# Route stage of a mixture-of-experts layer: modulation products moved behind the placement products on TensorE

## The diff under test

The call of `mod.products(pe)` in TensorE's program of `route` goes from behind the logits to behind the placement products.

```diff
             last.then_inc(gated, 1)
-            mod.products(pe)
-
             def gate_up(n):
                 f, c = n % KT, n // KT
                 if n >= 2:
...
                     last = pe.matmul(where[:, i, :], (earlier if j == i else ones_bf)[:], chosen[:, j, :],
                                      start=(j == 0), stop=(j == i))
             last.then_inc(placed, 1)
+            mod.products(pe)
             for n in range(2, KT * CHUNKS):
                 gate_up(n)
             pe.wait_ge(hid_done, KT * CHUNKS)
```

## What the kernel has to compute

```python
def _gate(x, gate_w, gate_bias):
    scores = jax.nn.sigmoid(x @ gate_w.T)
    sc = scores + gate_bias
    grp = sc.reshape(n, G, E // G)                          # 4 groups of 8 experts
    group_scores = jax.lax.top_k(grp, 2)[0].sum(-1)
    _, gidx = jax.lax.top_k(group_scores, TG)               # the best 2 groups
    ...
    _, topk_idx = jax.lax.top_k(tmp, K)                     # the best 4 experts
    topk_w = jnp.take_along_axis(scores, topk_idx, axis=1)
    return (topk_idx, topk_w / (topk_w.sum(-1, keepdims=True) + 1e-20) * SCALE)

def _moe(x, topk_idx, topk_w, w1, w2, w3):
    flat_e = topk_idx.reshape(-1)
    oh = jax.nn.one_hot(flat_e, E, dtype=jnp.int32)
    pos = (jnp.cumsum(oh, axis=0) * oh).sum(-1) - 1         # place in the expert's list
    keep = pos < CAP
    slot = jnp.where(keep, pos, CAP)
    buf = jnp.zeros((E, CAP, H), x.dtype).at[flat_e, slot].set(x_rep, mode='drop')
    h = jax.nn.silu(jnp.einsum('ech,ehf->ecf', buf, w1)) * jnp.einsum('ech,ehf->ecf', buf, w3)
    ob = jnp.einsum('ecf,efh->ech', h, w2)
    ...
    return (y.reshape(n, K, H) * topk_w[:, :, None]).sum(1)

shared = jax.nn.silu(x @ shared_gate) * (x @ shared_up) @ shared_down
return (out + shared).reshape(b, s, h)
```

## Where the time went without the edit

| | before |
|---|---|
| median of 3 runs | 1570.13 us |
| the profiled execution's own time | 1572.59 us |
| its span in the profile | 1570.9 us |
| mean granted TensorE clock | 0.923 |
| TensorE (PE) busy | 1337.2 us, 85% |
| VectorE (DVE) busy | 1010.5 us, 64% |
| ScalarE (ACT) busy | 776.2 us, 49% |
| GpSimd (POOL) busy | 286.6 us, 18% |

### Profiler output for the unedited kernel

How to read it: one execution, slowest core, us unless ns; L and a number is a source line. 1 busy time by engine, 2 the same in 40 slices (tenths; PEclk the granted TensorE clock), 3 DMA queues, 4 the chain that set the end, 5 groups by cost and what they waited for, 6 DMA issues and landing times. The chain is left out here.

```text
span 1570.9 us, 24752 instructions
## 1 busy us (share of the span) xinstructions
PE 1337.2 (85%) x8628; PEld 1115.3 (71%) x8628; DVE 1010.5 (64%) x2239; ACT 776.2 (49%) x1852; POOL 286.6 (18%) x448
## 2 busy tenths in 40 slices
PE   5999999999999755218999999999889899799426
PEld 4898998999998623107888888888766466688215
DVE  4577677677677552256787778777744388644784
ACT  3566566566565213125666666666441365521621
POOL 2211111111010163754223112221100000000000
PEclk9999999999999677659999999999979999999858
DMA  5000000000000534111000000001110200000000
GB/s 198 14 15 14 15 15 14 15 14 15 8 1 23 229 144 145 58 41 62 8 1 25 8 8 19 7 1 61 41 61 0 91 1 1 15 0 1 28 0 27
DMA packets 18250, 56.79 MB, mean 36 GB/s; under 512 B 4058, under 2 KB 7978, under 8 KB 16976
## 3 DMA queue, kind: packets, MB, share of 16 engines
q1 hardware_dynamic: 13136, 49.01, 8.8%
q0 software_dynamic: 3840, 5.14, 1.1%
q10 hardware_dynamic: 1152, 1.05, 0.2%
HBM read 51.10 MB, written 9.44 MB: 39 GB/s over the span
## 5 line engine op out<-in xcount | busy, mean ns | idle before, releaser
L530 PE MATMUL acc<-pt,v 128*128 128x256 f32 (+1 forms) x960 | 140.8, 288 | 1.8 <-DVE att L789 1.8
L500 PE MATMUL acc<-k,q 128*128 128x512 f32 (+3 forms) x576 | 124.7, 343 | 0.0
L530 PEld LDWEIGHTS acc<-pt,v 128*128 128x128 f32 x960 | 121.8, 190 | 2.1 <-DVE att L789 2.1
L647 ACT ACTIVATE pt<-acc 128x512 fp32r<-128x512 f32 (+1 forms) x192 | 87.2, 489 | 72.4 <-PE acc L513 70.4
L181 ACT ACTIVATE ht<-acc,modc 128x128 f32<-128x128 f32 x128 | 49.1, 454 | 144.7 <-PE acc L171 143.4
L1675 ACT ACTIVATE wmod<-acc,nmax 128x128 f32<-128x128 f32 (+5 forms) x96 | 69.3, 722 | 94.6 <-DVE nmax L1848 94.6
L156 POOL TENSOR_TENSOR rstd<-veps,half_neg 128x1 f32<-128x1 f32 x64 | 36.4, 570 | 432.1 <-DVE veps L150 432.0
L635 ACT ACTIVATE ht<-acc,nmax 128x128 f32<-128x128 f32 (+7 forms) x128 | 95.1, 743 | 38.3 <-DVE nmax L767 35.6
L480 PE MATMUL acc<-h_part,qk_part 128*128 128x512 f32 x384 | 103.2, 406 | 4.9 <-DVE h_part L805 4.9
L500 PEld LDWEIGHTS acc<-k,q 128*128 128x128 f32 x576 | 96.4, 190 | 12.6
L777 DVE TENSOR_TENSOR pt<-acc,pt 128x512 fp32r<-128x512 f32 (+1 forms) x192 | 99.6, 547 | 8.2 <-ACT pt L647 8.2
(11 more groups left out here) (394 smaller groups left out, 3250.6 us busy)
## 6 DMA issues: line engine op xcount, KB each, us to landing
wmod<-in_wmod SPq DMA_DIRECT2D x4, 1536.0 KB, 6.7
wexp<-in_l_wexp SPq DMA_DIRECT2D x8, 768.0 KB, 19.4
arena<-in_l_wo SPq DMA_DIRECT2D x2, 2048.0 KB, 11.1
picked<-in_l_wexp SPq DMA_DIRECT2D x5, 768.0 KB, 11.2
early<-in_l_wqk SPq DMA_DIRECT2D x14, 257.0 KB, 2.6
arena<-in_arena SPq DMA_DIRECT2D x1, 3072.0 KB, 12.7
arena<-in_arena SPq DMA_DIRECT2D x1, 2310.0 KB, 8.3
wlast<-in_l_wexp SPq DMA_DIRECT2D x3, 768.0 KB, 9.3
```

Source lines behind the costliest of these rows:

```text
L500: pe.matmul(S[u % 2][:, c:e], q[b][mq][:, i * P:i * P + P], k[b][mk][:, c:e], start=(mq + mk == 0), stop=(mq == 1 and e < n))
L530: last = pe.matmul(V[:, at:], v[h % 3][mv][:, j, :], pt[d % 2][mp][:, j, at:], start=(j + mv + mp == 0), stop=(mv == 1 and j == 2 * a + 1))
L647: act.activation(pt[d % 2][0][:, 4 * c:4 * c + m, u % 2 * P:u % 2 * P + P], T[at % 2][:, 0:m * P].rearrange("p (t d) -> p t d", t=m), ACT. ...
```

## A guess before measuring

TensorE's queue order, not its load, was taken to bound the route stage; the placement ending between 547.2 and 548.6 instead of 553.2 saves 4.6 to 6.0 us, likeliest 5.5, giving 1564.6 us, range 1562.2 to 1567.0.

## Measured

About level: a run takes 0.38% less time than it did.

| | before | after |
|---|---|---|
| median | 1570.13 us (1569.14 to 1571.34, 5 runs) | 1563.82 us (1562.87 to 1566.61, 5 runs) |
| ratio, 95% interval | | 0.9962 (0.9947 to 0.9976) |
| the profiled execution's own time | 1572.59 us | 1566.61 us |
| its span | 1570.9 us | 1564.9 us |
| mean granted TensorE clock | 0.923 | 0.92 |

The account below looks back on a forecast made before the run.

Parts of the forecast that it names:

- two of its terms: In the route stage: gate and up products needing some 13.7 us, and a placement of 1.1 us, about twice that at half clock.
- first gate and up pair: On TensorE right behind the logits: starts at about 532.8, needs some 13.7 us at half clock, ends at about 546.5.
- The branch that was pushed back: Shared expert's products on TensorE: second gate and up pair pushed to 553 to 559, branch ending long before 603.46, no cost.
- The rival: Scatters issued during the expert weights' load stall until near 560, readback stays, about 1570 us; chance of within 0.2%: 0.11.
- the likeliest figure: Gain from the placement products ending earlier than 553.2 us: likeliest 5.5 us, within 4.6 to 6.0 us.
- a sooner rise: TensorE clock during the first gate and up products: if it rises sooner, they end before the selection; no size given.
- the forecast loss: On TensorE before the placement: gate and up products at half clock end 0.8 us behind the selection.
- The placement: Placement products on TensorE: 1.1 us at full clock, about twice that at half, ending between 547.2 and 548.6.

## Afterwards

### Why the prediction was right in its mechanism, and where two of its terms were off

**The cause.** TensorE runs its program in order. Before the change, the 36 placement products, which give each token's place in its expert's list, stood behind work that nobody needed yet, and VectorE waited 7.46 us for them, while 32 scatters of token rows on GpSimd and the whole expert stage waited for the indices that VectorE makes from them. With the modulation products behind the placement that wait is 1.24 us. From the end of the selection to the first scatter the traces show 12.01 us before and 5.80 after, 6.21 us less, and the medians 6.31 us less (1570.13 to 1563.82 us). From the first scatter to the experts' first transpose nothing changed (45.70 and 45.64 us).

**It is the queue, not the modulation products.** With those left in front and the first gate and up pair moved behind the placement instead, the kernel took 1564.66 us, against 1570.54 beside it: the same gain. With the modulation products doubled it took 1563.46 us with both copies behind the placement and 1578.89 us with both in front: the second copy held TensorE 9.0 us longer behind the placement, where it was free, and 8.35 us longer in front, where it cost 8.35 us.

**The branch that was pushed back has room.** The prediction said that the shared expert's branch ends long before it is needed. It ended at 576.1 us after the change and 576.9 before; the last scatter was issued at 593.0. Even with doubled products it ended 8.8 us before the last scatter.

**The rival happened in part, and cost nothing.** The prediction's strongest way to no gain was that the earlier scatters would stall, in their issue or their landing, in the load of the expert weights. They did run into it: the DMA share was 1.01 to 1.02 up to 562 us. The issues did not stall: they came about every 1.28 us from the third on, in the load and behind it. The landings did. From issue to landing (least, median, greatest, us), the three scatters before the change that were issued by 561.5 us took

```profile
DMA to landing us min/median/max: 2.4/3.2/4.0
```

and after the change the seven issued by 562 us, then the 25 behind them:

```profile
DMA to landing us min/median/max: 3.5/5.7/6.0
DMA to landing us min/median/max: 2.1/2.1/2.7
```

As the issues go one by one for 40 us, the last ones, which the readback waits for, fall in a quiet time (DMA share 0.06 in 577 to 594 us). So the slow landings at the start do not reach the end.

**The two terms that were off.** The gain was forecast as 4.6 to 6.0 us, likeliest 5.5, and came out at 6.2 to 6.3, just above; the time was forecast as 1564.6 us, with a range of 1562.2 to 1567.0, and was 1563.8. Two terms were too high, both from the clock:

- The first gate and up pair was sized at 13.7 us, as if at half clock to its end, and so as ending 0.8 us behind the selection. It took 9.80 us: the granted clock was 0.50 up to 539 us and 0.97 from there to 543.7, and the pair ended 3.4 us ahead of the placement. Before the change the clock had risen only at about 545, and the likeliest figure took the low clock to fill the same stretch of time, whatever ran in it. The prediction also said that a sooner rise would let the pair end before the selection; that is what happened. This removed 0.8 us of the forecast loss. For that case its own terms give more than the 6.0 us it named: a selection at 545.75 us and a placement of 1.1 us end at 546.9 instead of 553.2, which is 6.3 us.
- The placement was sized at 1.1 us at full clock and "about twice that at half". It did run at half clock (0.50), and VectorE's wait for it was 1.24 us; with the pair moved instead of the products it ran at full clock (1.00), and the wait was 1.16 us. The first and last placement products, of the kernel before at full clock (1.00 in 552.1 to 553.2 us), then after the change:

```profile
552.12 0.18 PE L1014 MATMUL acc<-chosen,earlier 128*128 128x32 bf16 x1
553.00 0.18 PE L1014 MATMUL acc<-chosen,earlier 128*128 128x32 bf16 x1
```

```profile
547.12 0.21 PE L1012 MATMUL acc<-chosen,earlier 128*128 128x32 bf16 x1 [3.42 <-DVE chosen L1099]
548.07 0.19 PE L1012 MATMUL acc<-chosen,earlier 128*128 128x32 bf16 x1
```

So they followed each other every 25 ns at full clock (0.88 us over 35 steps) and every 27 ns at half (0.95 us over 35): these bf16 matmuls of 32 columns lost 0.07 us in all to the clock. The Trainium skill, "TensorE: Matmul & The Clock Gate", section "Wait — 56ns, not 53.3ns?", says that two matmuls never start less than about 25 ns apart, however small they are, and that on the low clock they start N divided by 1.2 GHz apart, N being the number of columns. An estimate from that page for N = 32 on the low clock is 26.7 ns. This case's traces agree with both.

**What is not the change.** The two profiled spans differ by 6.0 us. That is close to the 6.2 us of the change only because two other differences nearly cancel: 1.31 us lost before the stage and 1.03 us won after the experts' start. A second profile of the unchanged kernel before differed by 3.25 us in that last part alone.

### What to carry to other kernels

On an engine that takes its work in order, look for the wait whose releaser was itself busy with something nobody needs yet; what lies between the moment the inputs are ready and the moment the awaited work starts is the gain. Which piece is moved does not matter as long as what is left in front ends before the inputs are ready: here TensorE then waited 3.42 us with the modulation products moved and 0.60 us with the gate and up pair moved. With only the row part of the products moved, something was still in the way, and the kernel took 1568.09 us. Put the moved work where its consumer has slack, and measure that slack by doubling it there. When a sum multiplies by the clock, do so only for work that the clock sets, and read from the trace when it rose and what ran then.

### What the runs showed of the hardware

- In the kernel before, the granted clock stayed at 0.50 (1.2 GHz) through the logits, the column products and the row products, from 525.8 to 545.2 us, though TensorE was busy for all but 2.0 us of it, and rose as the gate and up products ran. With these right behind the logits it rose at about 539. With the modulation products doubled in front it was still 0.50 up to 549, and 0.90 in 549 to 555. After the change it fell to 0.50 again within a wait of 3.42 us.
- The same 16 gate and up matmuls took 7.12 us before the change, 9.80 after it, and 10.17 and 8.91 in two profiles of the kernel with the column products left in front, by where the rise of the clock fell. The Trainium skill, "TensorE: Matmul & The Clock Gate", section "What's actually happening", says that the number of matmuls run on the low clock varies from run to run of one kernel; the pair of 10.17 and 8.91 us agrees, though the two come from different chips.
- GpSimd issued 32 indirect scatters at one pace (from the third on mostly 0.97 us each, 0.30 us between), whether the DMA engines were full (share 1.01 in 558.5 to 562 us after the change) or nearly idle (0.06 in 577 to 594). Only the landing was slower: a median of 5.7 us for those issued while the engines were full, and of 2.1 us behind that.
